# A routed stage of a four-layer tower: the fourth block's rows are picked on chip, the fifth block's weights are issued earlier

## The chip, the cores and the metric

The kernel runs on one core of a Trainium2 chip, as one program of five engines: TensorE (PE in the rows), VectorE (DVE), ScalarE (ACT), GpSimd (POOL) and SyncE (SP). SyncE only issues transfers and waits. The metric is the device time of one execution in microseconds (us), lower is better.

## What is computed

A small tower takes 576 tokens (16 sequences of 36) of 256 numbers through four layers. Each layer has a mixing part (a recurrence or a scan) and a feed-forward part. Three of the feed-forward parts send each token to some of 7 or 8 experts. The change concerns the first of them, `_L0_ffn_ref`, where each token goes to the one expert with the highest score out of E = 8. An expert is a product from 256 to 1024 numbers, a silu, and a product back.

```python
def _L0_ffn_ref(x, rms_w, gate_w, W1, b1, W2, b2):
    ms = jnp.mean(x * x, axis=-1, keepdims=True)
    xn = x * jax.lax.rsqrt(ms + EPS) * rms_w
    logits = jnp.einsum('btd,ed->bte', xn, gate_w)
    scores = jax.nn.softmax(logits, axis=-1)
    top1_idx = jnp.argmax(scores, axis=-1)
    top1_score = jnp.max(scores, axis=-1)
    out = jnp.zeros_like(xn)
    for e in range(E):
        h = jax.nn.silu(jnp.einsum('btd,df->btf', xn, W1[e]) + b1[e])
        ye = jnp.einsum('btf,fd->btd', h, W2[e]) + b2[e]
        out = jnp.where((top1_idx == e)[..., None], ye, out)
    return out * top1_score[..., None]
...
    h = _L0_tok_ref(x, L0_tok_W, L0_tok_b)
    h = h + _L0_attn_ref(_layernorm(h, axis=-1), L0_attn_A, L0_attn_B, L0_attn_C, L0_attn_gamma, L0_attn_beta)
    h = h + _L0_ffn_ref(_layernorm(h, axis=-1), L0_ffn_rms_w, L0_ffn_gate_w, L0_ffn_W1, L0_ffn_b1, L0_ffn_W2, L0_ffn_b2)
```

## The kernel before

The tokens lie in five tiles of up to 128 tokens on the partitions. `H` is the running sum and `XH` its normalized copy. The first routed stage is called `ffn0`.

**Blocks.** Tokens of one expert are brought together in slots. A block is a group of 64 slots (kind S) or 128 slots (kind P) that all belong to one expert. The stage has 13 blocks of the kinds `SSS PP SSS P SSS P`, counted from 0 in the code, so blocks 3, 4, 8 and 12 are P. The title and the diff's names count as the code does from here on: "block 3" is the fourth block and "block 4" the fifth. Each block needs the weights of its expert, 2052 KB in one transfer. They go into a ring of four buffers (`RING`), so block b can only be loaded when block b-4 has been used up. Block 4 shares its buffer, `wsh`, with block 0.

**How a block gets its rows.** Blocks 0, 1 and 2 always hold the first 64 tokens of experts 0, 1 and 2. Their rows are picked on chip in `x_chosen`: VectorE writes a matrix of zeros and ones (`one_hot`, in `chosen_rows`), and TensorE multiplies `XH` by it, so the rows come out transposed as the products need them. The other blocks go through HBM. VectorE works out each token's slot (`places` writes `pos`, and `posu` as whole numbers). GpSimd scatters the rows of `XH` by these slots to `x_slots` in HBM (`dispatch`, line 1506, five transfers). SyncE waits until all five have landed (`scattered`) and then reads the slots back (`load_rows`). Two of these transfers, lines 467 and 470, bring the rows of all P blocks (`x_big`, 384 KB, and the last block's 128 KB) and count on the semaphore `x1`. Two more, line 464, bring the S blocks' rows. TensorE transposes the rows of a block in `x_transposes` (line 615).

**The order on TensorE.** `emit(b, ...)` issues for each block: the first half of the product up of block b, the second half of the product down of block b-1, the rows of block b+1 (picked or transposed), the second half up of b, and the first half down of b. `downd` counts finished halves of products down. Between blocks stand two small pieces (`between`): transposes of the gates after block 1 and `place_transposes` (line 722) after block 2. Nearly all products are recorded under line 556, the helper's line, so they are told apart by what they read and by their place. One fp32 product is two records.

**The order on SyncE.** In `run` for `ffn0`, SyncE waits until VectorE has written the experts' numbers (`eid_ready`), loads block 3, waits for `scattered`, issues the four row transfers, and then loads blocks 4 to 11, each after the block four places before it is done (`downd`). Block 12 has its own buffer. Results of a block are copied by ScalarE to one of two buffers `y_s` and stored to HBM (`y_slots`, from ScalarE's queue). ScalarE copies the result of block b only when the store of block b-2 has landed.

Of the kernel before, what the change touches and what calls it, by code (L numbers as in the profile page):

```python
# [103 lines left out]
HOT0 = {"ffn0": 0, "ffn2": 5, "ffn3": 7}  # L104
HOT_PLACED = {"ffn0": 4, "ffn2": 5}
LG = 12 * E


HU = {"ffn0": (512, 512), "ffn2": (384, 320), "ffn3": (384, 320)}
# [34 lines left out]
def tower(nc, patches, w_tok, w_rnn, w_moe0, b2_moe0, w_in, w_x, w_dt, w_out, w_l1, be2_l1, w_up, w_gates, w_down,  # L144
# [3 lines left out]
    with ctx:  # L148
# [5 lines left out]
        def sem(name):  # L154
            if name not in sems:
                sems[name] = ctx.enter_context(nc.semaphore(name))
            return sems[name]
# [256 lines left out]
        def _(sp):  # L414
# [32 lines left out]
            def expert_blocks(name, w):  # L447

                s = STAGE[name]
                nb, at = NBLK[name], BLK0[name]  # L450

                def expert_of(b):
                    return sp.value_load(eid[0:1, bass.ds(b, 1)], min_val=0, max_val=NEXP[name] - 1)

                def load_block(b, e):
                    n_ = sum(HLEN[name])
                    src = w[bass.ds(e, 1), :, :].rearrange("e p n -> (e p) n")
                    sp.dma_start(weights_of(name, b)[:, 0:n_], src).then_inc(sem(f"w{RING[name][b % 4]}"), 16)

                def load_rows():  # L460
                    mid, n_s = SB * NP[name], NS_[name] + FIXED_S[name]
                    def small():
                        for i, (u0, u1) in enumerate(((0, 6), (6, n_s))):
                            sp.dma_start(x_small[i][:, 0:u1 - u0, :], x_slots[mid + HB * u0:mid + HB * u1, :]
                                         .rearrange("(u r) d -> r u d", r=HB)).then_inc(sem("x0"), 16)

                    sp.dma_start(x_big[:, 0:NP[name], :], x_slots[0:mid, :].rearrange("(u r) d -> r u d", r=SB))\
                        .then_inc(sem("x1"), 16)
                    for b in range(sent, nb):
                        sp.dma_start(rows_of(name, b), x_slots[slot_of(name, b):slot_of(name, b) + SB, :]).then_inc(sem("x1"), 16)  # L470
                    small()

                sent = nb - LASTS[name]

                def begin():
                    for b in range(int(name == "ffn0"), FIXED_S[name]):
                        load_block(b, b)

                def run():
                    sp.wait_ge(sem("eid_ready"), s + 1)  # L480
                    for b in range(FIXED_S[name], 4):
                        if name == "ffn2" and b == 3:
                            sp.wait_ge(sem("scattered"), 16 * SCAT[s])
                            load_rows()
                            sp.wait_ge(sem("sdown"), 2 * CS)
                        load_block(b, expert_of(b))
                    if name != "ffn2":
                        sp.wait_ge(sem("scattered"), 16 * SCAT[s])
                        load_rows()
                    for b in range(4, sent):  # L490
                        e = expert_of(b)
                        sp.wait_ge(sem("downd"), 2 * (b - 4) + (2 * at + 2))
                        load_block(b, e)

                return begin, run
# [58 lines left out]
        def _(pe):  # L554
# [50 lines left out]
            def routed(name):  # L605
# [13 lines left out]
                def x_chosen(b):  # L619

                    pe.wait_ge(sem("one_hot"), HOT0[name] + b + 1)
                    at_ = HB * (b % 2)
                    for d in range(KD):
                        for j in range(NT):
                            for c in range(2):
                                last = mm(PS[64 * c:64 * (c + 1), 7 - b % 2, SB * d:SB * d + HB],
                                          tile(XH, j)[:, 128 * d + 64 * c:128 * d + 64 * (c + 1)],
                                          one_hot[b // 2][0:TILE_N[j], j, at_:at_ + HB], j == 0, j == NT - 1)
                    last.then_inc(sem("xt_t"), 1)

                def up(b, p, x, kind):

                    if x == 0 and b < nb - LASTS[name]:
# [53 lines left out]
                def emit(b, hb, p, kind, before, after):  # L687
                    up(b, p, 0, kind)
                    if before:
                        down(b - 1, 1 - p, 1, before)  # L690
                    elif name != "ffn0":
                        pe.wait_ge(sem("side_added"), STAGE[name] + 1)
                    if b + 1 < ONE_HOT[name]:
                        x_chosen(b + 1)
                    elif after:
                        x_transposes(b + 1, 1 - p, after)
                    up(b, p, 1, kind)
                    down(b, p, 0, kind)
# [857 lines left out]
        def _(dve):  # L1556
# [135 lines left out]
            def chosen_rows(name, b):  # L1692
# [8 lines left out]
                        ins.then_inc(sem("one_hot"), 1)  # L1701
                dve.wait_ge(sem("one_hot"), HOT0[name] + b + 1)

            def places(name, second, between=None):

                s = STAGE[name]
# [239 lines left out]
            gates("ffn0", False, False)  # L1946
            places("ffn0", False)
            gate_shares("ffn0", False, True)
            placed_rows("ffn0", 0)
            row_weights("ffn0", False)  # L1950

# [413 lines left out]
```

## Time and profile before

| what | value |
|---|---|
| median of 3 runs | 775.46 us (774.1 to 775.47) |
| span of the profiled execution, first to last instruction | 771.9 us |
| what lies outside the span, against the median | 3.56 us |
| the profiled execution's own total time | not listed beside its span |
| TensorE busy (modelled ends), instructions | 686.1 us, 6493 products |
| DVE, ACT, POOL busy | 357.5, 255.9, 133.1 us |
| mean granted TensorE clock, as a share of 2.4 GHz | 0.986 |

The first routed stage takes the stretch from about 76 us to 185 us of the span. Busy shares are means over stages that have little in common, so they say nothing on this stage. It is read from its own stretch.

### The profile page before, as it was taken

How to read it: one execution, taken by the hardware profiler on the slowest of the kernel's cores; microseconds unless marked ns; L12 is line 12 of the kernel's file. 1: busy time of each engine (PE TensorE's matmuls, PEld its weight loads, DVE VectorE, ACT ScalarE, POOL GpSimd, SP SyncE). 2: the span in 40 equal slices, each digit the busy share in tenths (PEclk: the TensorE clock that was granted, in tenths of full speed). 3: DMA queues.
4: the chain of work that ended last, by engine and by line, in shares of the span. 5: the costliest groups of instructions: out<-in, count | busy, mean ns of one | idle time of the engine just before them, and what ended most of it. 6: DMA issues, size and time to landing. Idle time of an engine off the chain costs nothing.

```text
span 771.9 us, 16067 instructions
## 1 busy us (share of the span) xinstructions
PE 686.1 (89%) x6493; PEld 521.9 (68%) x6493; DVE 357.5 (46%) x1060; ACT 255.9 (33%) x639; POOL 133.1 (17%) x100
## 2 busy tenths in 40 slices
PE   9988869898866698989988999999985998999996
PEld 6665658795533355765755578988964556999885
DVE  3328640005999876567759651111126762111113
ACT  1332334552633404462593222222210121222221
POOL 2000200001199900113050040000040030000004
PEclk9999989999999999999999999999997999999999
DMA  9960179915455230000000869999318037899913
GB/s 315 394 225 0 36 246 384 391 72 208 141 133 153 65 124 0 1 2 0 1 0 1 346 231 382 365 355 378 142 55 332 30 133 243 329 385 363 356 44 93
DMA packets 30932, 143.85 MB, mean 186 GB/s; under 512 B 4624, under 2 KB 16720, under 8 KB 24336
## 3 DMA queue, kind: packets, MB, share of 16 engines
q1 hardware_dynamic: 23888, 132.86, 46.6%
q0 software_dynamic: 2240, 5.90, 2.4%
q10 hardware_dynamic: 4736, 4.13, 1.6%
q8 instruction: 49, 0.80, 0.4%
q14 instruction: 19, 0.16, 0.1%
HBM read 133.15 MB, written 9.71 MB: 185 GB/s over the span
## 4 chain that ended last, share of the span: by engine, by line
PE 55%; DVE 17%; issue 10%; DMA 7%; POOL 5%; ACT 4%; SPq 1%; DVEq 0%; POOLq 0%; ACTq 0%
PE PS L556 52%; DVE arena L2037 4%; DMA y_slots<-arena 2%; POOL arena L1519 2%; PE PS L615 2%; DMA arena<-bc_scratch 1%; DMA arena<-y_slots,posu 1%; DMA x_slots<-XH,posu 1%; POOL arena L1532 1%; PE PS L579 1%; DVE stats L1600 1%; DVE stats L1593 1%; POOL arena L1545 1%; DVE arena L2162 1%; DMA arena<-w_tok 1%
## 5 line engine op out<-in xcount | busy, mean ns | idle before, releaser
L556 PE MATMUL PS<-arena 128*64 128x64 f32 (+4 forms) x3060 | 244.0, 265 | 11.7 <-DVE arena L2165 3.1
L556 PEld LDWEIGHTS PS<-arena 128*64 128x64 f32 (+1 forms) x3060 | 207.4, 155 | 39.4 <-issue 14.9
L556 PE MATMUL PS<-warm 128*128 128x512 bf16 (+2 forms) x425 | 97.8, 364 | 15.4 <-DVE rs L1584 14.1
L1823 DVE TENSOR_TENSOR arena<-arena,PS 128x384 f32<-128x384 f32 (+1 forms) x66 | 26.9, 407 | 178.4 <-ACT arena L1201 178.4
L556 PEld LDWEIGHTS PS<-warm 128*128 128x128 bf16 (+1 forms) x425 | 38.8, 102 | 56.9 <-DVE rs L1584 17.3
L1519 POOL DMA_INDIRECT arena<-y_slots,posu x25 | 23.6, 945 | 308.6 <-DMA y_slots<-arena 301.9
L1201 ACT ACTIVATE arena<-PS 128x384 f32<-128x384 f32 (+1 forms) x66 | 27.3, 414 | 131.9 <-PE PS L556 131.8
L1532 POOL TENSOR_TENSOR arena<-arena 128x1152 f32<-128x1152 f32 x16 | 56.3, 3521 | 35.4 <-DVE arena L2037 35.4
L556 PE MATMUL PS<-arena,ident 128*128 128x512 f32 (+1 forms) x128 | 38.0, 440 | 21.5 <-POOL arena L1532 21.5
L556 PE MATMUL PS<-arena,wsh 128*64 128x64 f32 (+3 forms) x680 | 50.5, 249 | 2.7 <-ACT arena L1193 2.1
L1506 POOL DMA_INDIRECT x_slots<-XH,posu x25 | 24.1, 965 | 163.6 <-DVE posu L1762 156.9
L1836 DVE SCALAR_TENSOR_TENSOR H<-arena,wgt,H 128x256 f32<-128x256 f32 (+1 forms) x25 | 12.0, 480 | 84.1 <-DMA arena<-y_slots,posu 84.0
L556 PEld LDWEIGHTS PS<-arena,wsh 128*64 128x64 f32 (+1 forms) x680 | 45.5, 159 | 6.1 <-issue 3.0
L556 PEld LDWEIGHTS PS<-arena,ident 128*128 128x128 f32 x128 | 20.5, 190 | 39.4 <-POOL arena L1532 24.1
L2037 DVE TENSOR_TENSOR_SCAN arena<-PS,arena 128x576 f32<-128x576 f32 x32 | 41.6, 1341 | 0.0
L1138 ACT ACTIVATE dev<-rs 128x5 f32<-128x5 f32 x19 | 4.1, 216 | 103.3 <-DVE rs L1584 103.2
L1349 ACT ACTIVATE PS<-arena 128x560 f32<-128x560 f32 x32 | 23.3, 731 | 35.5 <-DVE arena L2037 35.5
L556 PE MATMUL PS<-wsh,arena 128*64 128x128 f32 (+1 forms) x208 | 28.7, 318 | 0.0
L1540 POOL TENSOR_TENSOR arena<-arena,rowv 128x512 f32<-128x512 f32 (+1 forms) x12 | 13.6, 1159 | 76.7 <-ACT arena L1396 76.7
L556 PE MATMUL PS<-arena,wx 128*128 128x128 f32 (+2 forms) x124 | 23.5, 332 | 3.0 <-DVE arena L1803 2.9
L556 PE MATMUL PS<-arena,wrnn_s 128*64 128x64 f32 x560 | 24.4, 228 | 1.8 <-issue 0.2
L556 PEld LDWEIGHTS PS<-arena,wrnn_s 128*64 128x64 f32 x560 | 19.3, 137 | 9.5 <-ACT arena L1289 8.7
(304 smaller groups left out, 937.2 us busy)
## 6 DMA issues: line engine op xcount, KB each, us to landing
arena<-w_moe SPq DMA_DIRECT2D x24, 2176.0 KB, 10.1
arena<-w_moe SPq DMA_DIRECT2D x9, 2052.0 KB, 10.7
wsh<-w_moe SPq DMA_DIRECT2D x8, 2176.0 KB, 10.1
arena<-bc_scratch SPq DMA_DIRECT2D x32, 288.0 KB, 3.8
wsh<-w_moe SPq DMA_DIRECT2D x3, 2052.0 KB, 10.7
y_slots<-arena ACTq DMA_DIRECT2D x19, 128.0 KB, 9.2
wx<-w_moe SPq DMA_DIRECT2D x1, 2176.0 KB, 17.7
wx<-w_sh SPq DMA_DIRECT2D x1, 2176.0 KB, 8.8
```

Of the source, the lines that this page charges most:

```text
L556: return nc.tensor.matmul(out_, l, r, start=start, stop=stop, skip_group_check=True)
L579: last = nc.tensor.transpose(PS[:, j // 2, at:at + n_], XH[0:n_, j, 128 * d:128 * (d + 1)], ident[0:n_, 0:n_])
L615: last = nc.tensor.transpose(PS[:, 7 - p, SB * d:SB * d + n_], rows_of(name, b)[:, 128 * d:128 * (d + 1)], ident[0:n_, 0:n_])
L1201: nc.scalar.activation(firsts(sg_s[x][:, 0:3 * SB], n_), firsts(PS[:, 2 * x, 0:3 * SB], n_), ACT.Silu)\
L1349: nc.scalar.activation(inner(dA[d]), inner(dl[:, d, :]), ACT.Exp, scale=A_s[:, d, bass.ds(n, 1)])\
L1506: pool.indirect_dma_start(x_slots, bass.IndirectOffsetOnAxis(ap=posu[0:TILE_N[j], k, j:j + 1], axis=0), tile(XH, j), None).then_inc(sem("s ...
L1519: pool.indirect_dma_start(Yg[0:TILE_N[j], k, j * D:(j + 1) * D], None, y_slots[0:SLOTS[name], :], bass.IndirectOffsetOnAxis(ap=posu[0:TILE ...
L1532: nc.gpsimd.tensor_tensor(hC[:, n % 2, :, :], hs_[:, n % 2, :, :], bcC[:, n:n + 1, :].to_broadcast([128, KD, T]), ALU.mult)\
L1540: nc.gpsimd.tensor_tensor(u, u, row("g2", D, e)[0:TILE_N[j], None, :].to_broadcast([TILE_N[j], n, D]), ALU.mult)\
L1823: ins = v.tensor_tensor(firsts(hid_b[x][:, 0:full], n_), firsts(sg_s[x][:, 0:full], n_), firsts(PS[:, 2 * x + 1, 0:full], n_), ALU.mult)
L1836: link(v.scalar_tensor_tensor(tile(H, j), Yg[0:TILE_N[j], k, j * D:(j + 1) * D], wgt[0:TILE_N[j], k, j:j + 1], tile(H, j), ALU.mult, ALU.add))
L2037: v.tensor_tensor_scan(hs_[:, n % 2, d], dA[d], dBx[:, n % 2, d], 0.0, ALU.mult, ALU.add)\
```

## The change

In `ffn0`, block 3 no longer takes its rows from HBM. VectorE writes a matrix of zeros and ones of 128 columns (`picked_rows`): entry (token, r) is one where `pos` of the token equals block 3's first slot plus r. It goes into `one_hot[0]`, which blocks 0 and 1 have used by then. TensorE multiplies `XH` by it in 10 products (`x_picked`) in place of 2 transposes. On SyncE, the load of block 4's weights is moved from behind the wait for scattered rows and the four row transfers to ahead of them; it carries its wait for block 0's products with it. The scatter and the row transfers keep their sizes.

```diff
@@ -104,6 +104,7 @@
 HOT0 = {"ffn0": 0, "ffn2": 5, "ffn3": 7}
 HOT_PLACED = {"ffn0": 4, "ffn2": 5}
 LG = 12 * E
+PICKED = {"ffn0": 3, "ffn2": None, "ffn3": None}
 
 
 HU = {"ffn0": (512, 512), "ffn2": (384, 320), "ffn3": (384, 320)}
@@ -478,16 +479,20 @@
 
                 def run():
                     sp.wait_ge(sem("eid_ready"), s + 1)
-                    for b in range(FIXED_S[name], 4):
+                    ahead = 5 if name == "ffn0" else 4
+                    for b in range(FIXED_S[name], ahead):
                         if name == "ffn2" and b == 3:
                             sp.wait_ge(sem("scattered"), 16 * SCAT[s])
                             load_rows()
                             sp.wait_ge(sem("sdown"), 2 * CS)
-                        load_block(b, expert_of(b))
+                        e = expert_of(b)
+                        if b == 4:
+                            sp.wait_ge(sem("downd"), 2 * at + 2)
+                        load_block(b, e)
                     if name != "ffn2":
                         sp.wait_ge(sem("scattered"), 16 * SCAT[s])
                         load_rows()
-                    for b in range(4, sent):
+                    for b in range(ahead, sent):
                         e = expert_of(b)
                         sp.wait_ge(sem("downd"), 2 * (b - 4) + (2 * at + 2))
                         load_block(b, e)
@@ -626,6 +631,15 @@
                                 last = mm(PS[64 * c:64 * (c + 1), 7 - b % 2, SB * d:SB * d + HB],
                                           tile(XH, j)[:, 128 * d + 64 * c:128 * d + 64 * (c + 1)],
                                           one_hot[b // 2][0:TILE_N[j], j, at_:at_ + HB], j == 0, j == NT - 1)
+                    last.then_inc(sem("xt_t"), 1)
+
+                def x_picked(p):
+
+                    pe.wait_ge(sem("picked"), 1)
+                    for d in range(KD):
+                        for j in range(NT):
+                            last = mm(PS[:, 7 - p, SB * d:SB * (d + 1)], tile(XH, j)[:, 128 * d:128 * (d + 1)],
+                                      one_hot[0][0:TILE_N[j], j, :], j == 0, j == NT - 1)
                     last.then_inc(sem("xt_t"), 1)
 
                 def up(b, p, x, kind):
@@ -692,6 +706,8 @@
                         pe.wait_ge(sem("side_added"), STAGE[name] + 1)
                     if b + 1 < ONE_HOT[name]:
                         x_chosen(b + 1)
+                    elif b + 1 == PICKED[name]:
+                        x_picked(1 - p)
                     elif after:
                         x_transposes(b + 1, 1 - p, after)
                     up(b, p, 1, kind)
@@ -1701,6 +1717,18 @@
                         ins.then_inc(sem("one_hot"), 1)
                 dve.wait_ge(sem("one_hot"), HOT0[name] + b + 1)
 
+            def picked_rows(name):
+
+                dve.wait_ge(sem("xt_t"), BLK0[name] + 2)
+                base = slot_of(name, PICKED[name])
+                for j in range(NT):
+                    ins = v.tensor_scalar(one_hot[0][0:TILE_N[j], j, :], tri[0:TILE_N[j], 4, :], float(base),
+                                          pos[0:TILE_N[j], 0, j:j + 1], ALU.add, ALU.is_equal)
+                    if j < NT - 1:
+                        mark(ins)
+                    else:
+                        ins.then_inc(sem("picked"), 1)
+
             def places(name, second, between=None):
 
                 s = STAGE[name]
@@ -1946,6 +1974,7 @@
             gates("ffn0", False, False)
             places("ffn0", False)
             gate_shares("ffn0", False, True)
+            picked_rows("ffn0")
             placed_rows("ffn0", 0)
             row_weights("ffn0", False)
```

On TensorE, around the end of block 2's first half (`arena` is the large scratch tensor that holds weights, rows and hidden values; `w1`, `w2` are weight buffers, `x1` the semaphore of the P blocks' rows), the rows of before are:

```order
L556 MATMUL PS<-arena 64x64 [waits xbT,w1]
L556 MATMUL PS<-arena 64x64 x15
L556 MATMUL PS<-arena 64x128 [waits hid2]
L556 MATMUL PS<-arena 64x128 x7
L615 MATMUL PS<-ident,arena 128x128 [waits x1]
L615 MATMUL PS<-ident,arena 128x128
L556 MATMUL PS<-arena 64x64 x16
L556 MATMUL PS<-arena 64x128 [waits y_sb,hid2]
L556 MATMUL PS<-arena 64x128 x7
```

and of the change, whose lines are numbered a few higher:

```order
L561 MATMUL PS<-arena 64x64 [waits xbT,w1]
L561 MATMUL PS<-arena 64x64 x15
L561 MATMUL PS<-arena 64x128 [waits hid2]
L561 MATMUL PS<-arena 64x128 x7
L561 MATMUL PS<-arena,XH 128x128 [waits picked]
L561 MATMUL PS<-arena,XH 128x128 x9
L561 MATMUL PS<-arena 64x64 x16
L561 MATMUL PS<-arena 64x128 [waits y_sb,hid2]
L561 MATMUL PS<-arena 64x128 x7
```

The two transposes that wait for `x1` have become ten products that wait for `picked`. The first wait for `x1` now stands one block later, at block 4's transposes.

On SyncE, after the experts' numbers are there (TENSOR_LOAD reads an expert's number; `w_moe` are the experts' weights), the rows of before are:

```order
L458 DMA arena<-w_moe 128x4104
L467 DMA arena<-x_slots 128x3x256 [waits scattered]
L470 DMA arena<-x_slots 128x256
L464 DMA wrnn_s<-x_slots 64x6x256
L464 DMA TMP<-x_slots 64x3x256
L453 TENSOR_LOAD eid
L453 ISA x2
L458 ISA [waits downd]
L458 DMA wsh<-w_moe 128x4104
```

and of the change:

```order
L459 DMA arena<-w_moe 128x4104
L454 TENSOR_LOAD eid
L454 ISA x2
L459 ISA [waits downd]
L459 DMA wsh<-w_moe 128x4104
L468 DMA arena<-x_slots 128x3x256 [waits scattered]
L471 DMA arena<-x_slots 128x256
L465 DMA wrnn_s<-x_slots 64x6x256
L465 DMA TMP<-x_slots 64x3x256
```

Block 4's load (into `wsh`) with its wait has passed the wait for the scatter and all four row transfers, on the same queue.

## Rows read from the trace of the kernel before

**Rows 1.** TensorE's timeline, 95 to 102 us: start, length, engine, line, operation, count.

```profile
95.70 1.10 PE L556 MATMUL PS<-arena 128*64 128x64 f32 x32
96.63 1.05 PE L556 MATMUL PS<-wsh,arena 128*64 128x128 f32 x16
97.51 1.77 PE L556 MATMUL PS<-arena,XH 128*64 128x64 f32 x40
...
101.17 0.75 PE L704 MATMUL PS<-ident,comb 128*8 128x128 f32 x5
```

**Rows 2.** TensorE's timeline, 104 to 146 us; in brackets the idle time and its releaser.

```profile
104.16 0.44 PE L556 MATMUL PS<-arena 128*64 128x128 f32 x4 [0.51 <-issue]
109.89 0.69 PE L615 MATMUL PS<-ident,arena 128*128 128x128 f32 x2 [5.29 <-DMA arena<-x_slots]
...
115.28 3.08 PE L556 MATMUL PS<-arena 128*128 128x128 f32 x32
118.29 0.44 PE L615 MATMUL PS<-ident,arena 128*128 128x128 f32 x2
...
122.08 1.95 PE L556 MATMUL PS<-arena,wsh 128*128 128x128 f32 x16
123.86 1.89 PE L556 MATMUL PS<-arena 128*128 128x256 f32 x8
...
145.57 2.02 PE L556 MATMUL PS<-arena,wsh 128*128 128x128 f32 x16 [1.35 <-ACT arena L1193]
```

**Rows 3.** Stretches: busy time by engine, granted clock (PEclk), DMA share, GB/s.

```profile
104.60:109.85 5.25, 0.00 (x0) 0.00 (x0) 3.46 (x17) 0.55 (x2) 0.00 (x0) 0.83 0.56 156
109.85:118.29 8.44, 8.40 (x88) 7.14 (x88) 0.00 (x0) 3.19 (x12) 0.00 (x0) 0.70 0.96 328
118.29:125.69 7.40, 7.40 (x53) 6.71 (x51) 0.00 (x0) 3.58 (x13) 0.00 (x0) 1.00 1.02 430
112.00:156.00 44.00, 41.77 (x531) 36.58 (x529) 0.00 (x0) 21.05 (x82) 0.00 (x0) 0.97 0.96 383
```

**Rows 4.** The chain of work that ended last, three pieces: start, length, what.

```profile
96.53 8.89 DMA x_slots<-XH,posu
...
105.88 3.97 DMA arena<-x_slots
...
133.19 10.95 DMA y_slots<-arena
```

**Rows 5.** VectorE's timeline, 95 to 100 us.

```profile
95.70 0.20 DVE L1659 TENSOR_TENSOR comb<-gk,gs 128x40 f32<-128x40 f32 x1
99.40 1.37 DVE L1670 TENSOR_SCALAR arena<-tri,cnt,comb 128x128 f32<-128x128 f32 x5 [3.50 <-PE PS L556]
```

**Rows 6.** SyncE's timeline, 94 to 133 us: when transfers are issued.

```profile
94.76 0.38 SPq L458 DMA_DIRECT2D arena<-w_moe  x1
105.44 0.39 SPq L467 DMA_DIRECT2D arena<-x_slots  x1
...
109.20 0.36 SPq L458 DMA_DIRECT2D wsh<-w_moe  x1
110.33 0.36 SPq L458 DMA_DIRECT2D arena<-w_moe  x1
...
132.91 0.33 SPq L458 DMA_DIRECT2D wsh<-w_moe  x1
```

**Rows 7.** Transfers of 97 to 99 us: queue, packets, MB, share of 16 engines.

```profile
DMA packets 42, 0.69 MB, mean 345 GB/s; under 512 B 0, under 2 KB 0, under 8 KB 0
...
q1 hardware_dynamic: 42, 0.69, 93.7%
```

**Rows 8.** Page, part 3: GpSimd's queue over the whole run, packets, MB, share.

```profile
q0 software_dynamic: 2240, 5.90, 2.4%
```

**Rows 9.** SyncE's queue from 107 to 109 us, while rows are read back.

```profile
q1 hardware_dynamic: 492, 0.48, 81.4%
```

**Rows 10.** Block 4's load, issued 109.20: size, us from issue to landing.

```profile
wsh<-w_moe SPq DMA_DIRECT2D x1, 2052.0 KB, 10.5
```

## The prediction

> **What bounds it now.** I read the chain of waits first, then TensorE's timeline, then stretches of it, and last the queues. The chain runs through TensorE for most of this stage, but three pieces of it are transfers [rows 4]: the last scatter (96.53, 8.89 us), the rows that are read back (3.97 us, landed at 109.85), and a store of results (133.19, 10.95 us). TensorE's timeline shows what the first two cost. It ends block 1's last half at 104.60 and stands still for 5.29 us until block 3's rows are there [rows 2]. The stall is followed by something the idle time alone does not show: over the next 8.44 us the granted clock averages 0.70, while the 7.40 us after that have 1.00 [rows 3]. With two levels, 1.2 and 2.4 GHz, a mean of 0.70 means that 0.6 of the 8.44 us, or 5.1 us, ran at 1.2 GHz, until about 114.9. From there TensorE is nearly never idle up to 156 us (41.77 of 44.00 us busy), and the transfer engines are just as full (share 0.96, 383 GB/s) [rows 3]. So the stage has two near-equal limits behind the stall, and a gain must move both.
>
> **TensorE's path.** The mark that I follow is the start of block 4's transposes, 118.29 now [rows 2], since from there on the work is unchanged. Block 1's last half ends at 104.60 as before.
>
> The ten picks stand there in place of the wait. One fp32 product is two records, so they are 20 records of 128x128. No row shows this product itself. The nearest is the product up of block 4, 16 records with the same weights and columns, which takes from 122.08 to 123.86 [rows 2], 0.111 us each: 20 cost 2.2 us. The 64-wide picks of block 2 give a lower bound, 1.77 us [rows 1]; 16 records with their tail (1.95 us) give 2.4 us as an upper one. I take 2.2.
>
> Then follows what now runs at the low clock. At full clock it is priced by the same work elsewhere: the half up of an S block 0.93 us (95.70 to 96.63), a half down 0.88 us (96.63 to 97.51), five transposes 0.75 us [rows 1], and block 3's first half up with block 2's second half down 3.01 us (115.28 to 118.29, when the clock was back) [rows 2]. Sum 5.57 us. Block 4's transposes can then start at 104.60 + 2.2 + 5.57 = 112.4, which is 5.9 us earlier. Of this 5.29 is the stall, the rest is the clock less the picks.
>
> **The matrix.** VectorE's five instructions are priced by the five equal ones of line 1670, 1.37 us [rows 5]. VectorE is free at 95.90 and waits 3.50 us before that line, so they fill 1.37 of those 3.50 us and delay nothing. They end at about 97.3. TensorE asks at 104.60: 7.3 us of cover. Without that cover, each us would be a us of stall.
>
> **The moved load.** It now waits for block 0, whose last half down ends at about 97.6 [rows 1]. Behind that wait on SyncE stand the scatter's wait and the four row transfers, which could not go before 105.44 anyway [rows 6], so the wait itself costs nothing. What it buys: left in its place, block 4's load would be issued at 109.20 [rows 6] and land 10.5 us later [rows 10], at 119.7. Block 4's products now begin 3.79 us after its transposes (118.29 to 122.08) [rows 2], so they would want it at 116.2, and 3.5 of the 5.9 us would be given back. Issued at about 98 it lands by about 108.5. This half of the change carries more than half of the gain.
>
> What it may spoil: the rows are now behind 2052 KB. At 345 GB/s [rows 7] block 3's 2.1 MB take 6.1 us and are through at about 102. Block 4's take 4.9 us at 430 GB/s [rows 3], to about 107, or 6.1 us, to 108. The row transfers are on the same queue and start behind them. The P blocks' 512 KB are 512 packets of 1 KB, and 492 packets went in 2 us [rows 9], so from 108 they are in by 110.1 and seen a little later.
>
> The scatter comes first, and how much the extra load delays it no row shows. Below, nothing: it was issued before that load. Above: GpSimd's queue has 2240 packets [rows 8] for the run's 50 indirect transfers (25 scatters, 25 gathers by the code), 45 each or 2.8 on each of 16 engines. Between 97 and 99 us all 42 packets are weights [rows 7], though two scatters had been issued by then, so they wait behind queued weights. A weight packet holds an engine for 2 us x 16 x 0.937 / 42 = 0.71 us. If all 5.6 packets of two scatters each met one of block 4's, it would be 4.0 us more. But they had block 3's to meet already and landed at 105.42 with that. I take 1.5 us: seen at 106.9. From SyncE's first row transfer to the rows' landing are 4.4 us (105.44 to 109.85) [rows 4, 6]: 111.3, ahead of 112.4. I allow 0.5 us of stall all the same, which leaves 5.4 us.
>
> The Trainium skill ("DMA: Bandwidth & Descriptors", Queues, rings and completion order) says that each DMA engine takes turns between the queues that have work, a whole packet at a time. The rows agree only in part, as no scatter packet had a turn between 97 and 99 us. By taking turns alone the scatter would be 4.0 us late and block 4 would stall for 1.4 us; by the row I chose it stalls not at all.
>
> **The transfers' side.** Block 5's load follows the row transfers as block 4's did, 3.76 us after the first of them (105.44 to 109.20) [rows 6]: at 106.9 + 3.76 = 110.7, against 110.33 now. Behind that point the queue holds one block less, 2.1 MB, at 383 GB/s 5.5 us. So the stream of weights moves ahead by 5.5 - 0.4 = 5.1 us. Later loads wait for blocks used up, which come earlier with TensorE. The store's wait (10.95 us in a full queue, 1.35 us of TensorE's time at 145.57 [rows 2, 4]) meets the same traffic earlier and stays.
>
> **The sum.** TensorE's side gives 5.4, the transfers' 5.1; I take 5.3 us. The profiled execution's span of 771.9 becomes 766.6. The median of the runs lies 3.56 us above that span, which I leave as it is: 775.46 - 5.3 = 770.2 us. 0.2% or 1.55 us is about what a measurement of this kernel can tell from no change.
>
> **Rivals.**
>
> *The scatter takes turns with block 4's load.* It comes 4.0 us late instead of 1.5, so the rows land at 113.8 and block 4 stalls 1.4 us. If the rows are also read at half the pace of [rows 9], 2.1 us more, it stalls 3.5 us. The gain is then 5.9 less 1.4 to 3.5: 771.0 to 773.1. For it: the scatter's 8.89 us behind a single load. Against it: it was queued before the load. Chance 0.25.
>
> *The clock falls all the same.* If something other than the stall brings 1.2 GHz, 5.1 us at half clock stay, which cost 2.5 us: gain 2.9, 772.6. For it: nothing but that the cause is read from one sequence. Chance 0.06.
>
> *The store's wait goes as well.* If the queue is emptier at the earlier time, 1.35 us more are saved: 768.8. For it: one block less in the stream. Against it: block 8's load (132.91 [rows 6]) is issued just ahead of that store and moves with it. Chance 0.12.
>
> *The rows cross two full queues.* The scatter lands with block 4's load at 98 + 10.5 = 108.5, and the rows then take as long as the store did in a full queue, 10.95 us: 119.5, 1.2 us past today's 118.29, 776.7. It decides from the point where the rows land later than 118.3. Against it: nothing is issued behind them on SyncE before they are all issued. Chance 0.04.
>
> **How the numbers follow.** My forecast has the remaining 0.53, with a range of its own of 769.3 to 771.2. The predicted time is its middle, 770.2. With the store's rival below and the first two above, 768.3 to 772.8 leaves out about 2 in 10. Nearly all cases lie below 773.9: faster 0.90. Within 0.2%: 0.06, for a late scatter and a clock that falls together. Slower: 0.04.
>
> **What would show it.** No TensorE idle time at block 3; block 4's transposes near 112.4, or else waiting for `x_slots` until 113 to 116; a granted clock of 1.00 from 104 to 118; block 4's load issued at about 98; the scatter seen at 105.4 to 109; the picks 2.2 us long; block 5's load near 110.7. The prediction is wrong if block 4 waits for rows longer than about 3.5 us, if TensorE waits for weights of blocks 5 to 8, or if the store's wait grows by what was won.

## The result, and the profile after

| | median | lowest to highest | runs |
|---|---|---|---|
| before | 775.58 us | 772.18 to 781.46 | 12 |
| after | 773.28 us | 771.08 to 776.46 | 12 |

The ratio after to before on record is 0.9959, 95% interval 0.9939 to 0.9979, or 3.2 us faster; the two medians are 2.3 us apart, which lies inside that interval. A second measurement of the same kernel (below) gave 0.9983 [0.9966, 1.0000], 1.3 us. So the sign was right, but the gain is a quarter to three fifths of the 5.3 us that I forecast. The median itself lies 0.5 us above my range; 0.9959 of the 775.46 us that I started from is 772.3, inside it, and the second measurement's 774.1 is outside. The profiled execution took 772.52 us with a span of 770.3, only 1.6 under the 771.9 of before.

Lines of the changed kernel are numbered a few higher: the helper of all products is L561 (was L556), the transposes of rows L620 (L615), those of `XH` L584 (L579). TensorE's timeline around block 3, which answers to [rows 2]:

```profile
104.98 0.44 PE L561 MATMUL PS<-arena 128*64 128x128 f32 x4 [1.07 <-issue]
105.35 3.08 PE L561 MATMUL PS<-arena,XH 128*128 128x128 f32 x20
108.36 2.03 PE L561 MATMUL PS<-arena 128*64 128x64 f32 x48
110.31 0.86 PE L738 MATMUL PS<-ident,arena 128*128 128x128 f32 x5
111.11 3.08 PE L561 MATMUL PS<-arena 128*128 128x128 f32 x32
114.11 0.44 PE L620 MATMUL PS<-ident,arena 128*128 128x128 f32 x2
```

and the same as a stretch, which answers to [rows 3]:

```profile
104.98:114.11 9.13, 9.13 (x109) 7.78 (x109) 3.37 (x16) 3.72 (x14) 0.00 (x0) 1.00 1.00 327
```

TensorE is busy for all 9.13 us at a granted clock of 1.00. The 5.29 us of idle time are gone, and so is the stretch at 0.70. Block 4's transposes, the mark of the prediction, start at 114.11 with no bracket behind them: they wait for nothing. Before it was 118.29. SyncE's timeline (answers to [rows 6]) and the transfers of 95 to 112 us with their time to landing:

```profile
98.12 0.35 SPq L459 DMA_DIRECT2D wsh<-w_moe  x1
106.82 0.39 SPq L468 DMA_DIRECT2D arena<-x_slots  x1
107.26 0.49 SPq L471 DMA_DIRECT2D arena<-x_slots  x1
...
109.92 12.17 SPq L459 DMA_DIRECT2D arena<-w_moe  x3
```

```profile
wsh<-w_moe SPq DMA_DIRECT2D x1, 2052.0 KB, 12.9
...
arena<-x_slots SPq DMA_DIRECT2D x1, 128.0 KB, 5.8
```

Block 4's load goes at 98.12 and lands at about 111.0. The scatter is seen at 106.82. The last of the P blocks' rows land at 107.26 + 5.8, about 113.1: 1 us before TensorE wants them. VectorE writes the matrix in 1.07 us, and its later wait of 3.50 us shrinks to 2.51 (answers to [rows 5]):

```profile
96.08 1.07 DVE L1725 TENSOR_SCALAR arena<-tri,pos 128x128 f32<-128x128 f32 x5
99.66 1.36 DVE L1686 TENSOR_SCALAR arena<-tri,cnt,comb 128x128 f32<-128x128 f32 x5 [2.51 <-PE PS L561]
```

**Where the gain goes.** Each stage that sends tokens to experts begins with transposes of `XH`, and so does the part after it, so they are good marks. In TensorE's timeline they start, for the first routed stage, what follows it, the second routed stage, what follows that, and the third routed stage; before:

```profile
76.61 0.41 PE L579 MATMUL PS<-ident,XH 128*128 128x128 f32 x2 [0.57 <-DVE XH L1610]
...
187.04 0.69 PE L579 MATMUL PS<-ident,XH 128*128 128x128 f32 x2 [0.26 <-DVE XH L1610]
...
428.93 0.44 PE L579 MATMUL PS<-ident,XH 128*128 128x128 f32 x2 [0.28 <-DVE XH L1610]
...
588.66 0.64 PE L579 MATMUL PS<-ident,XH 128*128 128x128 f32 x2
...
612.82 0.44 PE L579 MATMUL PS<-ident,XH 128*128 128x128 f32 x2
```

and after:

```profile
76.87 0.41 PE L584 MATMUL PS<-ident,XH 128*128 128x128 f32 x2 [0.57 <-DVE XH L1626]
...
182.52 0.44 PE L584 MATMUL PS<-ident,XH 128*128 128x128 f32 x2 [0.28 <-DVE XH L1626]
...
423.08 0.44 PE L584 MATMUL PS<-ident,XH 128*128 128x128 f32 x2 [0.27 <-DVE XH L1626]
...
585.90 0.63 PE L584 MATMUL PS<-ident,XH 128*128 128x128 f32 x2
...
610.22 0.44 PE L584 MATMUL PS<-ident,XH 128*128 128x128 f32 x2
```

The differences of starts give the lengths. The first routed stage falls from 110.43 to 105.65 us, 4.8 won, close to the forecast. At 428.93 against 423.08 the lead is 5.85 us; 1.3 of it is won behind the stage by chance, since before's profile has a granted clock of 0.50 from 186.6 to 190.0 us. Then the second routed stage, which the change doesn't touch, takes 162.82 in place of 159.73, and the third with the end of the program (771.9 - 612.82, 770.3 - 610.22) 160.1 in place of 159.1. So 4.1 us are given back in two stages that the diff does not mention (3.0 on the mean of all profiles, in the table further down). TensorE's timeline in the second one shows a pause that grew; before and after:

```profile
463.38 2.85 PE L556 MATMUL PS<-arena 128*64 128x64 f32 x78
466.73 1.57 PE L556 MATMUL PS<-arena 128*64 128x64 f32 x34 [0.49 <-issue]
```

```profile
457.49 2.27 PE L561 MATMUL PS<-arena 128*64 128x64 f32 x60
462.47 2.04 PE L561 MATMUL PS<-arena 128*64 128x64 f32 x52 [2.70 <-issue]
```

"Issue" is time in which TensorE waited for nothing that the profile shows. It stands inside a row of equal products: after 78 of 112 records before, after 60 of 112 in the changed kernel. That is exactly 18 records, with their 18 weight loads 36 instructions, earlier, and 18 records are what the change adds to TensorE (page of the profile, part 1: x6493 before, x6511 after). The page lists a queue that could be meant, its packets 16 KB each (0.80 MB in 49), the same in both kernels:

```profile
q8 instruction: 49, 0.80, 0.4%
```

So the theory that I tested: the program's instructions are themselves fetched by transfers. Where a fetch falls in a stretch that is full of weights, TensorE runs dry for 0.5 to 2.7 us. New instructions move all later fetches to other places. The rival: the later stages vary from run to run, and the pauses are no cause.

The kept traces show the fetch itself. In before, TensorE is idle from 466.23 to 466.73 us, and one packet of that queue is moved between 464.10 and 465.15. In the changed kernel it is idle from 459.76 to 462.47, and the packet is moved between 459.90 and 461.05, only after TensorE has stopped. The queue's line in these two stretches, before and after:

```profile
q8 instruction: 1, 0.02, 5.7%
```

```profile
q8 instruction: 1, 0.02, 5.8%
```

It is so throughout. The 14 profiles of this document have 63 issue pauses of 0.45 us or more from 60 us on, and each of them ends 1.2 to 1.6 us after the end of such a packet. So these pauses are waits for instructions, and the later the packet, the longer the pause.

### The profile page after: what moved, and what is told of

The parts are those of the page before. It is cut to its first block, busy times and chain, and to the rows that moved or that the text cites. A ratio compares the mean times of both kernels' runs of the same rounds, so it can differ in the third digit from the quotient of the medians.

```text
span 770.3 us, 16108 instructions
## 1 busy us (share of the span) xinstructions
PE 687.0 (89%) x6511; PEld 522.2 (68%) x6511; DVE 358.1 (46%) x1065; ACT 255.5 (33%) x639; POOL 133.2 (17%) x100
## 4 chain that ended last, share of the span: by engine, by line
PE 59%; DVE 17%; issue 11%; POOL 4%; ACT 4%; DMA 3%; DVEq 0%; SPq 0%; POOLq 0%; ACTq 0%
PE PS L561 55%; DVE arena L2066 5%; POOL arena L1535 2%; PE PS L620 2%; DMA arena<-y_slots,posu 1%; PE PS L584 1%; DVE stats L1616 1%; DVE stats L1609 1%; POOL arena L1561 1%; DVE arena L2191 1%; DMA y_slots<-arena 1%; DMA arena<-bc_scratch 1%; POOL arena L1548 1%; DMA arena<-w_tok 1%; DVE H L1936 1%
## 5 line engine op out<-in xcount | busy, mean ns | idle before, releaser
L561 PE MATMUL PS<-arena 128*64 128x64 f32 (+4 forms) x3060 | 242.7, 263 | 15.3 <-issue 6.7
L561 PEld LDWEIGHTS PS<-arena 128*64 128x64 f32 (+1 forms) x3060 | 206.1, 154 | 43.0 <-issue 18.5
L561 PE MATMUL PS<-warm 128*128 128x512 bf16 (+2 forms) x425 | 97.2, 363 | 14.9 <-DVE rs L1600 13.6
L561 PEld LDWEIGHTS PS<-warm 128*128 128x128 bf16 (+1 forms) x425 | 38.6, 101 | 56.4 <-DVE rs L1600 16.8
L561 PE MATMUL PS<-arena,ident 128*128 128x512 f32 (+1 forms) x128 | 38.0, 440 | 21.5 <-POOL arena L1548 21.5
L561 PE MATMUL PS<-arena,wsh 128*64 128x64 f32 (+3 forms) x680 | 50.7, 249 | 2.8 <-issue 1.3
L561 PEld LDWEIGHTS PS<-arena,wsh 128*64 128x64 f32 (+1 forms) x680 | 45.6, 159 | 6.3 <-issue 3.3
L561 PEld LDWEIGHTS PS<-arena,ident 128*128 128x128 f32 x128 | 20.5, 190 | 39.4 <-POOL arena L1548 24.1
L561 PE MATMUL PS<-wsh,arena 128*64 128x128 f32 (+1 forms) x208 | 29.0, 319 | 0.2 <-issue 0.2
L561 PE MATMUL PS<-arena,wx 128*128 128x128 f32 (+2 forms) x124 | 23.8, 335 | 3.0 <-DVE arena L1831 2.9
L561 PE MATMUL PS<-arena,wrnn_s 128*64 128x64 f32 x560 | 24.4, 228 | 1.9 <-issue 0.3
L561 PEld LDWEIGHTS PS<-arena,wrnn_s 128*64 128x64 f32 x560 | 19.3, 137 | 9.6 <-ACT arena L1305 8.7
## 6 DMA issues: line engine op xcount, KB each, us to landing
wsh<-w_moe SPq DMA_DIRECT2D x3, 2052.0 KB, 12.9
```

Of the source, the lines that this page charges most:

```text
L561: return nc.tensor.matmul(out_, l, r, start=start, stop=stop, skip_group_check=True)
```

## The experiments

In all of them, the comparison is with the kernel before, run on the same chip. "Pause" is the issue pause in the second routed stage, with the records ahead of and behind it.

**Each half alone.** The picks without the moved load:

```diff
-                    ahead = 5 if name == "ffn0" else 4
+                    ahead = 4
```

> The picks alone; block 4's load stays behind the row transfers. My theory (the stall goes, and the moved load carries the rest): no TensorE idle time at block 3, block 4's transposes near 113.5 us, but block 4's load is issued near 109 us, lands near 119.7 us, and TensorE waits some 2 us for it; in the stage about 2 us are gained on the kernel before, against 4.2 us with both parts. The same 36 instructions more on TensorE as in the change, so the long fetch-like pause of the second routed stage (2.7 us without a releaser) should be there too and the whole should come out at 0.998 to 1.001 of before. Rival (the load's move is worth nothing, since it is hidden anyway): no wait at block 4, and the same ratio as the change, 0.996.

778.4 us, ratio 1.0025 [1.0005, 1.0044]. TensorE has no idle time at block 3, but its timeline shows that block 4's weights are now late:

```profile
121.57 2.05 PE L561 MATMUL PS<-arena,wsh 128*128 128x128 f32 x16 [3.33 <-DMA wsh<-w_moe]
```

The load without the picks (`x_transposes` for block 3 and no matrix):

```diff
-PICKED = {"ffn0": 3, "ffn2": None, "ffn3": None}
+PICKED = {"ffn0": None, "ffn2": None, "ffn3": None}
...
-            picked_rows("ffn0")
```

> Block 4's load ahead of the scatter's wait, no picks: block 3 still waits for the rows from HBM. My theory: the extra load makes the scatter about 1.4 us later (seen near 106.8 us) and the rows land near 113 us, so TensorE's idle time at block 3 grows from 5.3 to about 8 us, the clock falls as before, and the kernel is 2 to 3 us slower than before (1.003 to 1.004). Rival (loads and rows do not disturb each other): idle time 5.3 us, ratio 1.000 or below.

779.15 us, 1.0030 [1.0011, 1.0049]. TensorE's timeline, and a stretch with the clock:

```profile
113.19 0.69 PE L620 MATMUL PS<-ident,arena 128*128 128x128 f32 x2 [9.26 <-DMA arena<-x_slots]
```

```profile
103.00:127.00 24.00, 14.58 (x135) 12.59 (x131) 4.63 (x23) 6.80 (x26) 0.00 (x0) 0.72 0.82 266
```

Each half alone makes the kernel slower, but not in the same place. With the picks alone the first stage takes 110.58 us, as before (110.43): the wait moved, 3.33 us of it where some 2 were expected, and the 2 us that the stage should have won did not come. What this kernel loses, it loses in the later stages (table below). With the load alone the first stage takes 114.17. The rows behind one more load land at 113.2, as in the changed kernel, but here block 3 needs them: 9.26 us of idle time (about 8 expected), and the granted clock averages 0.72 over the stretch. The halves are worth something only together.

**The clock by itself.** Before, with 20 idle products (operands that nothing needs) in TensorE's wait for block 3, so that it is busy while it waits:

```diff
+                        if name == "ffn0" and b == 2:
+                            pe.wait_ge(sem("combT_ready"), 1)
+                            idle_products(20, 3)
                         x_transposes(b + 1, 1 - p, after)
```

> The kernel before, whose TensorE runs 20 idle bf16 products (4.3 us at 0.213 us each) on a bank that nobody reads while it waits for block 3's rows; nothing else changes but 40 instructions more. It takes the clock's part out of the stall and leaves the stall. My prediction's term (2.5 us for the clock alone): granted clock 1.00 from 104 to 118 us, block 4's transposes some 2.5 us sooner, ratio near 0.997. Rival (the low clock of the profiled run was a long case; the like run with shifted code had 3.4 us of it where the first had 6.8): 1.2 to 1.7 us, ratio 0.998 to 0.9985. Rival (the clock falls for another cause): low clock all the same, ratio 1.000 or above.

775.44 us, 1.0000 [0.9978, 1.0022]. TensorE's timeline and a stretch:

```profile
109.37 0.44 PE L615 MATMUL PS<-ident,arena 128*128 128x128 f32 x2 [0.71 <-DMA arena<-x_slots]
...
115.49 0.44 PE L615 MATMUL PS<-ident,arena 128*128 128x128 f32 x2
```

```profile
104.50:118.00 13.50, 12.79 (x127) 9.38 (x127) 3.21 (x16) 5.04 (x19) 0.00 (x0) 1.00 0.84 271
```

The clock stays at 1.00. From block 3's transposes to block 4's are 6.12 us, where before took 8.40 (109.89 to 118.29, [rows 2]): the clock was worth 2.3 us there. The total was expected at 0.997 and does not move. In the profile the first stage takes 107.37 us, 3.1 less than before, and the later stages 321.7 where kernels with nothing moved take 320.3 on the mean (table below). These 40 instructions move the later ones too: the pause stands at 58|54, 20 records earlier for 20 products.

**The picks by tile.** After, with the two loops of `x_picked` exchanged, so that the 64-row tile of tokens comes up once and not twice:

```diff
-                    for d in range(KD):
-                        for j in range(NT):
+                    for j in range(NT):
+                        for d in range(KD):
...
-                                      one_hot[0][0:TILE_N[j], j, :], j == 0, j == NT - 1)
+                                      one_hot[0][0:TILE_N[j], j, :], j == 0 and d == 0, j == NT - 1)
```

> The changed kernel with the picks' two loops swapped: both halves of a token tile one after the other, so that the four products of the last tile (64 rows of 128) stand together and TensorE changes between 128 and 64 rows twice in place of four times. Theory: each such change costs about 0.2 us in which the next weights are not loaded ahead, so the picks take 2.6 us in place of 3.0. Rival (the gaps come from the accumulation's end, not from the rows): 3.0 us as before. The whole time should be the changed kernel's less 0.4 us, which its measurement cannot tell: 0.995 to 0.996.

773.32 us, 0.9970 [0.9950, 0.9989]. TensorE's timeline:

```profile
103.83 2.69 PE L561 MATMUL PS<-arena,XH 128*128 128x128 f32 x20
106.45 2.03 PE L561 MATMUL PS<-arena 128*64 128x64 f32 x48
...
112.87 0.44 PE L620 MATMUL PS<-ident,arena 128*128 128x128 f32 x2 [0.60 <-DMA arena<-x_slots]
```

The picks take 2.62 us (103.83 to 106.45) against 3.01 (105.35 to 108.36): two changes between 128-row and 64-row operands fewer save 0.39 us. The starts of the single records say the same: they lie 0.11 us apart in both kernels, with two steps of 0.20 to 0.22 at each change of rows and, past the first record, nowhere else. Then block 4 waits 0.60 us for its rows. They are the next limit, right behind the picks.

**The later stages: TensorE's places.** Before, with 18 idle products behind the first routed stage, that is with the change's 36 further instructions on TensorE and nothing else of it:

```diff
             routed("ffn0")
+            idle_products(18, 3, 64)
```

> The kernel before with 18 small bf16 products (36 TensorE instructions, as many as the change adds) on a bank that nobody reads, at the end of the first routed stage, where TensorE is idle for 2.3 us anyway. Theory A (the pauses without a releaser come where TensorE runs out of fetched instructions, so they move with the number of instructions ahead of them): the pause of 0.49 us in the second routed stage moves 18 products earlier and grows to about 2.7 us as in the changed kernel, and the time is about 2 us longer than before (1.002 to 1.004). Theory B (that pause is chance, or comes from the change's transfers): 0.5 us as before, ratio 1.000.

777.32 us, 1.0026 [1.0009, 1.0044]. And the reverse: after, with 110 idle products (220 instructions) just ahead of the next scan, so that with the change's 36 it is 256 more. The expectation speaks of a wait of some 15 us there. In before it is 0.59 us, but TensorE waits 1.53 us in each later round of the scan, and these waits take up the delay. The theory assumes 64 bytes for an instruction: then 256 fill one fetch of 16 KB, and every later place is back. The number of packets agrees: 50 in the four padded kernels, 49 in the other ten.

```diff
+            idle_products(110, 7, 64)
```

> The changed kernel with 110 small bf16 products (220 instructions; with the change's 36 this makes 256) ahead of the scan, where TensorE waits some 15 us for its first operand. The instruction fetches are 16 KB, which is 256 instructions if one has 64 bytes. Theory A: behind them the pauses stand where they stood before, so the second routed stage has its 0.5 us again in place of 2.7 us; ratio to before 0.992 to 0.994. Theory B: no change against the changed kernel, 0.996.

771.4 us (6 runs), 0.9935 [0.9912, 0.9958]. The places moved as the theory says: the pause of the shifted kernel before stands at 60|52, that of the changed kernel shifted back at 78|34 (1.04 us). But the shifted kernel before had a pause of only 0.51 us there, so a place alone does not make one long.

**The same kernels again.** Is the length of a pause a property of the kernel or of the run?

> The kernel before once more, for a second look at the same program. If the low clock after the stall is always 6.8 us long, the stretch from the end of the wait to block 4's transposes is 8.4 us again; if it varies from run to run, as I now think, it lies between 5.7 and 8.4 us. The pause of the second routed stage stands after the same product; whether its length of 0.5 us repeats tells whether the code's place or the moment decides it.

One execution: 777.32 us, pause 78|34 again, but 1.58 us where it was 0.49. The low clock lasts 6.8 us again, and the stretch to block 4's transposes takes 8.05 us.

> The changed kernel once more. Theory A (the place of the instruction fetches decides the length of the pauses): 2.3 us near the third S block and 2.7 us in the second routed stage again. Theory B (the place is fixed, the length is the moment's): the same places, other lengths, between 0.5 and 2.7 us. The ratio to before should fall in 0.994 to 0.998 again.

774.3 us, 0.9983 [0.9966, 1.0000], pause 60|52 again, 2.43 us. In the first stage its pauses were shorter, and block 8, which waited for nothing in the first profile, now waits for the copy that waits for a store. TensorE's timeline:

```profile
141.37 1.80 PE L561 MATMUL PS<-arena,wsh 128*128 128x128 f32 x14 [1.58 <-ACT arena L1209]
```

So places belong to the kernel, and lengths vary with the run.

**Padding, three controls.** The picks by tile with the same 110 idle products:

> Both things that helped together: picks by tile, and 110 small idle products ahead of the scan, so that behind them TensorE's instructions stand where they stood before. Theory (the change wins about 5 us in its stage and its 36 instructions lose 2 to 3 us in the two later routed stages by where the fetches fall): ratio 0.992 to 0.995, the second routed stage 160 to 161 us from transposes to transposes, the last 159 to 160.5. Rival (the padded run's 0.9935 was luck): 0.996 to 0.998 as the changed kernel in its runs so far.

770.83 us, 0.9953 [0.9933, 0.9973], pause 78|34, 2.14 us. Before with 128 idle products, 256 instructions, so that no place moves:

> The control for the padding: the kernel before with 128 small idle products (256 instructions, one whole fetch) at the same place ahead of the scan. Theory (only the place relative to the fetches matters): nothing moves against the fetches, ratio 0.999 to 1.001, second routed stage 159.7 to 161, last 159 to 160.2. Rival (idle products ahead of the scan help by themselves, through the clock for instance): 0.996 to 0.998 here too.

776.11 us, 1.0016 [0.9994, 1.0039], pause 78|34, 1.59 us: padding as such gains nothing. The changed kernel shifted back once more:

> The changed kernel with the 110 idle products once more, since its first interval (0.9912 to 0.9958) touches that of the change. Theory: 0.992 to 0.9955 again, 2 to 3 us below the changed kernel without them. Rival: 0.996 to 0.998.

772.48 us, 0.9967 [0.9948, 0.9986], pause 78|34, 2.42 us. This lies between the theory and the rival. With TensorE's places restored the pause was still long in two of three kernels, so TensorE's 36 instructions are not the whole cause.

**VectorE's part.** The change also adds five instructions on VectorE. So a last kernel: before, with the 18 idle products of above and with `picked_rows`, whose matrix nothing reads (the definitions are as in the change):

```diff
             gate_shares("ffn0", False, True)
+            picked_rows("ffn0")
...
             routed("ffn0")
+            idle_products(18, 3, 64)
```

> Open is why TensorE's pause in the second routed stage is long (2.36 to 2.70 us) in the kernels that have the change's code on TensorE and VectorE, and 0.51 us in the kernel before with 36 idle instructions on TensorE alone. This kernel is the one before with those 36 instructions and with the change's matrix on VectorE, which nothing reads: order of transfers, picks and the first stage's rows are as before. Theory A (what the five instructions move on VectorE, with the places on TensorE, makes the pause long): the pause stands between 60 and 52 records and is over 2 us, the second routed stage takes 162 to 163 us from its gate's transposes to the next layer's, the ratio is about 1.003 to 1.006. Rival B (the pause's length is decided by when transfers and rows of that moment run, which differs from run to run and not by VectorE's instructions): the pause at the same place is 0.5 to 1.6 us, the second routed stage 160 to 161 us, the ratio 1.001 to 1.003, as with the 36 instructions alone.

778.82 us, 1.0040 [1.0017, 1.0062]. Here is what this kernel's TensorE and SyncE did in the second routed stage,

```profile
460.44 2.27 PE L557 MATMUL PS<-arena 128*64 128x64 f32 x60
465.36 2.04 PE L557 MATMUL PS<-arena 128*64 128x64 f32 x52 [2.65 <-issue]
```

```profile
453.96 0.38 SPq L468 DMA_DIRECT2D arena<-x_slots  x1
```

and what the one without VectorE's five instructions did there:

```profile
461.02 2.27 PE L556 MATMUL PS<-arena 128*64 128x64 f32 x60
463.81 2.04 PE L556 MATMUL PS<-arena 128*64 128x64 f32 x52 [0.51 <-issue]
```

```profile
455.48 0.38 SPq L467 DMA_DIRECT2D arena<-x_slots  x1
```

With both moved, the kernel before has the changed kernel's long pause (2.65 against 2.70 us) and loses 0.4%, 3.1 us, with not one product of the change in its path. The stage's transposes of `XH` start at 426.02 here and 426.58 there, so SyncE issues the rows' transfers 27.9 us into the stage with VectorE's instructions and 28.9 without. Over all profiles, worked out from such rows. What the later stages take is the second routed stage plus the third to the end, without the part between them; "all pauses" is the sum of their issue pauses of 0.45 us or more; times in us:

| moved | kernels | rows issued after | pause | all pauses | later stages |
|---|---|---|---|---|---|
| nothing | before, before again, before padded, load only | 28.8 to 29.6 | 0.49 to 1.59 | 1.4 to 3.4, mean 2.7 | 318.8 to 321.0, mean 320.3 |
| TensorE | before shifted, wait kept busy (40 instructions) | 28.8, 28.9 | 0.51, 1.34 | 3.7, 3.7 | 321.7, 321.7 |
| VectorE | after shifted back, again, by tile padded | 28.0 to 28.5 | 1.04 to 2.42 | 2.3 to 4.2, mean 3.6 | 320.2 to 322.0, mean 321.3 |
| both | after, after again, by tile, picks only, before both shifted | 27.9 | 2.36 to 2.70 | 4.7 to 6.2, mean 5.3 | 322.7 to 324.0, mean 323.3 |

Both moves together cost about 3 us behind the first stage, each alone about 1, and all five kernels with both are above all four with none. Of the 3.0 us, 2.6 are longer or additional waits for instructions. That the added instructions cost this is shown. How the cost divides between the two engines is less sure: it rests on the profiles, since the intervals of the two shifted kernels overlap (1.0009 to 1.0044 with TensorE's alone, 1.0017 to 1.0062 with both). By which steps VectorE's five make the rows 1 us earlier and a packet of instructions later is not shown: that the fetch then meets the rows' transfers fits the rows above, but no run separates it.

## Why the prediction was right in the stage and too large in the sum

- **The stall and the clock.** Right. There is no idle time at block 3 and the clock is 1.00. The clock's term was 2.5 to 2.9 us; kept busy, the kernel before got 2.3 back. How long the low clock lasts varies: the other four profiles of before's first stage have it for 3.4 or 6.8 us in all, with a stall of 4.1 to 6.9 us and 7.4 to 8.1 us from there to block 4's transposes, so that the clock is worth 1.3 to 1.9 us in them. Terms that are read off one execution carry that spread.
- **The picks.** Mis-sized: 2.2 us with 2.4 as the upper bound, measured 3.0. The pitch of 0.111 us came from a product whose operands all have 128 rows. The picks end each of their two sums with the tile of 64 tokens, and a change of rows costs about 0.2 us (0.39 for two, by the loops exchanged): four changes make up the missing 0.8.
- **Block 4's transposes.** 112.4 forecast, 114.11 measured. The stage began 0.26 us later, the issue pause ahead of the picks was 1.07 and not 0.51, the picks cost 0.8 more: 1.6 of the 1.7.
- **The matrix.** Free in its place, as forecast (2.51 us of VectorE's wait left), but not free for the rest of the program.
- **The moved load.** Right in kind: 3.5 us forecast if left in its place, 3.33 measured with the picks alone. That the numbers are so close is luck, since TensorE wanted the weights at 118.2 and not 116.2, and they came at 121.6 and not 119.7. In its new place the load landed at 111.0 (12.9 us after its issue) where I had 108.5.
- **The scatter and the rows.** Seen at 106.82 (106.9 forecast), but landed at 113.1 and not 111.3. The rows took 5.8 us behind the weights where I had 4.4. It cost nothing only because TensorE was 1.7 late too. The margin was 1.0 us, and faster picks used it up. What was mis-sized is the load ahead of the rows: in all seven profiles with the moved load the rows land 14.9 to 15.8 us after that load's issue, 2 to 3 us behind its weights, whenever the scatter was seen. The scatter itself, from its last issue to SyncE's first row transfer, took 8.7 to 10.5 us with the load ahead (mean 9.6) and 8.8 to 9.2 in the seven without it (mean 9.0), so that the 1.5 us I took for it was met in the first profile by luck. The rule of the Trainium skill ("DMA: Bandwidth & Descriptors", Queues, rings and completion order), by which the engines take turns, gave a scatter 4.0 us late and a stall of 1.4; the measured delay is 1.4 us (105.44 to 106.82), 0.3 of which is the later start of the stage, and there is no stall. So the rival built on it did not happen; that the median of 773.28 us lies near its 771.0 to 773.1 is chance.
- **The transfers' side.** Block 5's load went at 109.92 (110.7 forecast). Block 8's went at 128.73 in place of 132.91, 4.2 us ahead where I had 5.1; TensorE was as far ahead (118.29 to 114.11).
- **The store's wait.** It was a rival that it goes. TensorE waited 1.35 us before, nothing in one profile after, 1.58 in the other. It did not go: 13 of the 14 profiles have it, with 0.45 to 2.62 us. In the one without it TensorE had just waited 2.27 us for instructions (137.30), against 0.63 in the other profile after.
- **The sum.** 5.3 us was the stage's gain, and the stage did gain about that: 105.65 and 105.14 us in the two profiles after, 110.43 and 111.81 in the two of before. Over all profiles with the same first stage it is 105.1 to 106.9 in four (mean 105.7) against 108.4 to 111.8 in five (mean 110.2), 4.5 us. The step that failed is "from there on the work is unchanged", from which I took the stage's gain for the kernel's. The same work is paused elsewhere once 36 instructions on TensorE and five on VectorE stand ahead of it. By the last kernel that costs 3.1 us: against a kernel that carries the same extra instructions, the change is worth 0.9959 / 1.0040 to 0.9983 / 1.0040, 0.992 to 0.994, or 4.4 to 6.3 us, each with some 2.3 us either way by the intervals. None of my rivals had a term outside the stage.

All three padded versions of the change are faster than before (0.9935, 0.9967, by tile 0.9953). Their intervals overlap with those of the change itself (0.9959, 0.9983), so that they beat it is not shown.

## What to carry to other kernels

An added instruction has a price at its place and another one in every later stage, where it moves the points at which TensorE runs out of instructions. Before a gain of under 1% is judged, compare the lengths of the stages that the change doesn't touch, and time the old kernel with the same number of idle instructions added on the same engines. When a stall is removed, look at once for what lands next: here each half of the change without the other lost 0.3%: the load alone made the old wait longer, and the picks alone moved it to the weights and still paid for the added instructions.

## What was not expected of the hardware

A pause with no releaser stands at the same record in every execution of a kernel (78|34 in before twice, 60|52 in after twice), while its length goes from 0.49 to 1.58 us between two executions of one program. It moves by exactly the 18 records added, and 256 added instructions put it back at the same record. Each of 63 such pauses ends 1.2 to 1.6 us after a packet of 16 KB on the queue named "instruction" has ended. Between products with 128 and with 64 rows of operands TensorE lost about 0.2 us at each change, against a pitch of 0.11 us between equal ones.
